# Two-layer normalise-and-convolve on one core: statistics chain, ring fill and start of the next image's forward transform rearranged

**Profiler page.** The page is one execution under the profiler, slowest core; times in us unless marked ns, Lnnn a source line. Parts: engine busy times, 40 slices in busy tenths (PEclk is TensorE's granted clock), DMA queues, the critical chain, the costliest instruction groups (busy, mean ns, idle before and its releaser), DMA issues. The chain is left out here.

```text
span 3963.5 us, 100745 instructions
## 1 busy us (share of the span) xinstructions
PE 3713.5 (94%) x44214; PEld 2704.6 (68%) x44214; DVE 2480.3 (63%) x3911; ACT 1726.3 (44%) x2722; POOL 0.2 (0%) x4
## 2 busy tenths in 40 slices
PE   3799989999899999999899998999989999999989
PEld 2484579746796459955699456984679645895559
DVE  6754687447774397744976468754777439772296
ACT  3551267313672147611575025730367214761156
POOL 0000000000000000000000000000000000000000
PEclk9899989999999999999999999999999999999999
DMA  7876447754577447765478644775547754673334
GB/s 275 281 205 233 179 146 260 258 203 181 173 260 258 183 149 237 255 256 191 139 246 277 235 172 138 259 267 210 191 160 258 258 199 149 223 260 128 148 112 158
DMA packets 264898, 829.34 MB, mean 209 GB/s; under 512 B 31888, under 2 KB 35984, under 8 KB 240912
## 3 DMA queue, kind: packets, MB, share of 16 engines
q1 hardware_dynamic: 261904, 822.82, 60.2%
q10 hardware_dynamic: 2560, 0.08, 0.0%
HBM read 537.58 MB, written 285.21 MB: 208 GB/s over the span
## 5 line engine op out<-in xcount | busy, mean ns | idle before, releaser
L808 PE MATMUL banks<-image,arena 128*128 128x512 f16 (+1 forms) x6864 | 1336.2, 358 | 18.3 <-PEq L726 14.1
L808 PEld LDWEIGHTS banks<-image,arena 128*128 128x128 f16 x6864 | 673.9, 98 | 679.9 <-issue 22.6
L891 PE MATMUL banks<-taps_hi,arena 128*128 128x96 f16 (+2 forms) x9216 | 608.3, 205 | 56.8 <-DVE stage L1089 23.6
L966 DVE COPY image<-banks 128x512 f32<-128x512 f32 x120 | 83.0, 692 | 842.2 <-PE banks L808 842.2
L891 PEld LDWEIGHTS banks<-taps_hi,arena 128*128 128x128 f16 x9216 | 535.2, 100 | 66.0 <-issue 58.7
L926 ACT ACTIVATE image<-banks 128x512 f32<-128x512 f32 x120 | 71.7, 597 | 1144.3 <-PE banks L808 1144.3
L891 PE MATMUL banks<-taps_lo,arena 128*128 128x96 f16 (+2 forms) x4608 | 553.3, 205 | 4.8 <-issue 4.8
L582 PE MATMUL banks<-dct_scaled,transposed 128*128 128x128 f32 x4096 | 542.8, 276 | 2.6 <-DVE image L621 2.6
L1073 DVE TENSOR_TENSOR arena<-image,arena 128x512 f16<-128x512 f32 x512 | 353.8, 694 | 284.2 <-ACT image L949 284.0
L856 PE MATMUL banks<-transposed,idct_scaled 128*128 128x512 f32 x1024 | 520.3, 594 | 0.0
L582 PEld LDWEIGHTS banks<-dct_scaled,transposed 128*128 128x128 f32 x4096 | 498.6, 192 | 4.9 <-issue 4.9
(11 more groups left out here) (109 smaller groups left out, 4324.6 us busy)
## 6 DMA issues: line engine op xcount, KB each, us to landing
image<-in_x SPq DMA_DIRECT2D x256, 512.0 KB, 6.2
arena<-a_split SPq DMA_DIRECT2D x256, 512.0 KB, 4.7
x_transposed<-transposed SPq DMA_DIRECT2D x512, 256.0 KB, 4.5
out<-stage SPq DMA_DIRECT2D x240, 512.0 KB, 4.2
arena<-x_transposed SPq DMA_DIRECT2D x72, 1024.0 KB, 4.8
stage<-in_x SPq DMA_DIRECT2D x28, 2048.0 KB, 7.7
transposed<-in_x SPq DMA_DIRECT2D x28, 2048.0 KB, 7.7
stage<-x_transposed SPq DMA_DIRECT2D x56, 1024.0 KB, 4.9
```

The lines of the kernel that those rows point to most:

```text
L808: last = nc.tensor.matmul(bank, a_ring[:, k % 2, c, w_part, o * P:(o + 1) * P], Z16[:, part, c, x_part, k, :], start=(c == 0 and w_part == ...
L891: nc.tensor.matmul(banks[r][:, at * C:(at + hi - lo) * C], h_ring[:, g % HSLOTS, s, u, at_row:at_row + P], t_part[:, r, lo * C:hi * C], st ...
```

**Timings so far.**

| what | us |
|---|---|
| time, median of 3 runs | 3966.94 (3959.45 to 3973.39) |
| the profiled execution's own time | 3965.28 |
| its span in the trace | 3963.5 |
| PE busy (share of span) | 3713.5 (94%) |
| DVE busy | 2480.3 (63%) |
| ACT busy | 1726.3 (44%) |
| mean granted TensorE clock | 0.976 |

**Computes.**

```python
# layer 0: group norm, then per channel-frequency k a 512x512 matrix over the rows
x = x + conv0(gn(x), weight)      # Xhat = x . M ; Chat[k] = Ahat[k] @ Xhat[k] ; out = Chat . M  (M: 16-point DCT)
# layer 1: group norm, then a 3x3 convolution with 16 -> 16 channels
x = x + conv2d(gn(x), filters) + bias

def gn(v, G=8, eps=1e-5):         # statistics over rows, columns and the 2 channels of a group
    g = v.reshape(B, H, W, G, C // G)
    m, s = g.mean((1, 2, 4)), g.var((1, 2, 4))
    return ((g - m) / sqrt(s + eps)).reshape(v.shape)
```

**Patch.** The program that turns the next image's statistics into `x_negmean` and `dct_r` leaves the convolution and is done inside the inverse transform, at given groups; as its small matmuls write the last of the eight banks, the inverse transform's products use three banks instead of four. For the groups 2 to 11 of the ring VectorE now normalises in place, two groups ahead, and ScalarE only copies the result to fp16; groups 0, 1 and from 12 on are done as before. The forward transform of the next image starts at step 4 instead of step 6, so that six groups instead of ten are left in the last step, and the stores of transposed groups around the loads of the first matrices are counted accordingly.

```diff
-F_AT = 6
+F_AT = 4
+B_BANKS = 3
+X_MEANS_AT, X_MOMENTS_AT, X_ROOTS_AT, X_SCALES_AT = 8, 16, 28, 36
+DVE_FIRST = range(2, 12)
...
                     if following is not None:
                         for k in range(2):
-                            for _ in range(2):
+                            for _ in range(min(2, NG // 2 - kept)):
                                 keep(sp, kept)
                                 kept += 1
                             reach(sp, c_product, STEPS)
...
# TensorE, inverse transform
-                        if g >= 4:
-                            reach(pe, b_sum, g - 3)
-                        nc.tensor.matmul(ps[:, AHEAD + g % 4, :], idct_s[:, :], xt[:, g % XTS, :],
+                        if g >= B_BANKS:
+                            reach(pe, b_sum, g - B_BANKS + 1)
+                        if following is not None:
+                            if g == X_MEANS_AT:
+                                x_means_pe(pe)
+                            if g == X_MOMENTS_AT:
+                                x_variances_pe(pe)
+                        nc.tensor.matmul(ps[:, AHEAD + g % B_BANKS, :], idct_s[:, :], xt[:, g % XTS, :],
...
# TensorE, convolution
-                                if n == 1:
-                                    reach(pe, y_dve, Y_TAPS + 1)
-                                    x_means_pe(pe)
-                                if n == 3:
-                                    x_variances_pe(pe)
                                 if n == F_AT:
                                     reach(pe, x_dve, X_DONE)
+                                    reach(pe, y_dve, Y_ALL)
...
# ScalarE
                     for g in range(NG):
+                        if following is not None and g == X_ROOTS_AT:
+                            x_roots_act(act)
...
+                            if g in DVE_FIRST:
+                                reach(act, c_first, g - DVE_FIRST.start + 1)
+                                nc.scalar.activation(split_of(g, 0), image_of(g), ACT.Copy).then_inc(c_norm, 1)
+                                continue
...
-                            if n == 4:
-                                x_roots_act(act)
...
# VectorE, inverse transform (after group g's residual sum and group g-1's statistics)
+                        if following is not None:
+                            if g == X_MEANS_AT + 4:
+                                x_moments(dve, tx)
+                            if g == X_MOMENTS_AT + 4:
+                                x_scales(dve, tx)
+                            if g == X_SCALES_AT:
+                                x_matrix(dve, tx)      # the last four operations of the old x_scales
...
# VectorE, convolution
                             for g in range(done, split_goal(n)):
+                                if g + 2 in DVE_FIRST:
+                                    nc.vector.tensor_scalar(image_of(g + 2), image_of(g + 2), h_scale, h_shift,
+                                                            ALU.mult, ALU.add).then_inc(c_first, 1)
                                 reach(dve, c_norm, g + 1)
...
-                                if n == 2:
-                                    x_moments(dve, tx)
-                                if n == 4:
-                                    x_scales(dve, tx)
```

More of the change, by code:

```diff
@@ L202, in build @@
         pads_zero = sem("pads_zero")
+        c_first = sem("c_first")
         c_norm, c_lo, c_product, c_out = (sem(n) for n in ("c_norm", "c_lo", "c_product", "c_out"))
@@ L298, in x_scales, with x_matrix @@
             assert t.n - t.before == X_VARIANCES
+        def x_matrix(dve, t):
             reach(dve, x_act, 1)
@@ L482, in _ @@
                 x_scales(dve, t)
+                x_matrix(dve, t)
         end_block()
@@ L699, in image_done @@
             add(STEPS, c_product, c_out)
+            add(len(DVE_FIRST), c_first)
             add(Y_ALL, y_dve)
@@ L986, in _ @@
                         reach(dve, restage_in[j % QUADS], RESTAGED * (j // QUADS + 1))
-                        nc.vector.tensor_tensor(image_of(g), ps[:, AHEAD + g % 4, :]
+                        nc.vector.tensor_tensor(image_of(g), ps[:, AHEAD + g % B_BANKS, :]
                                                 .rearrange("p (u h i) -> p u h i", u=2, h=HALVES),
@@ L1075, in _ @@
                             done = split_goal(n)
-                            if following is not None:
-                                if n == 2:
-                                    x_moments(dve, tx)
-                                if n == 4:
-                                    x_scales(dve, tx)
                             reach(dve, c_product, n + 1)
```

**Outcome.** The kernel needs nearly the same time, 0.29% more.

| what | before | after |
|---|---|---|
| time, median of 12 runs each, us | 3957.72 (3950.49 to 3973.39) | 3971.31 (3964.94 to 3976.27) |
| the profiled execution's own time, us | 3965.28 | 3976.27 |
| its span in the trace, us | 3963.5 | 3974.5 |
| PE busy, us | 3713.5 | 3707.0 |
| DVE busy, us | 2480.3 | 2495.1 |

The ratio of after to before is 1.0029, with a 95% interval of 1.0015 to 1.0042: the change makes the kernel slower by about 0.3%, some 12 us (the medians differ by 13.6).

A forecast was written before the change was run, and what follows sets the result against it. The prediction took TensorE to bound nearly everything. Per image, gains of 1 and 1.5 us less 0.5 us lost net 2 us, about 14 us over seven images, hence 3953 us, range 3928 to 3974 us.

The forecast's parts named there:

- the shorter tail: After the convolution: saves nothing by itself, as TensorE is busy 12.03 of 13 us and work only moves.
- strongest way to the other side: Tail: first matrix 2 to 3 us late, normalisation slow; 1.5 us longer per image, about 3978 us; chance of slower 0.12.
- Ring fill: Convolution's start: VectorE's pace 1.05 to 1.25 us per group instead of 1.41; 1 us gained per image at first eviction.
- Idle time filled by the earlier forward transform: First full convolution steps: two steps' forward work and the chain's removal fill part of 3.4 us idle; 1.5 us gained.
- the statistics chain taken out of the convolution: First convolution steps: some 2.8 us of VectorE work removed, counted within the 1.5 us gain from filled idle time.
- Inverse transform, 0.5 us lost: Inverse transform: the statistics chain falls to a VectorE with little slack there; 0.5 us lost.

**Why the prediction was wrong.**

The forecast was 3953 us, faster than before, with a range of 3928 to 3974 us. Measured were 3971.31 us, slower by 0.29% (0.15 to 0.42%). The direction does not hold. That the time lies in the range is luck: the forecast took 14 us off 3966.94 us, the median of the three runs of before that were known then, and twelve runs gave 3957.72. Counted from there the range would have ended at about 3965 us.

**Main cause.** After a convolution TensorE finishes the forward transform of the next image and then starts the mixing, for which the first matrix must have been loaded into the buffer that the convolution has just given up. In the kernel before and after the change alike, the first matrix has landed only 12.7 us after the convolution's end. Ten groups of forward transform kept TensorE away from it until 15.25 us; six would until 9.9. The tail ended at 12.8 us. TensorE stood 33.0 us over seven images until this load had landed, where before it stood 14.1 us for the change to the next image's program alone. With only the loads of the first two matrices issued ahead of the stores of the last three pairs of groups, the changed kernel took 3944.15 us instead of 3971.31, 0.34% faster than before (0.20 to 0.49%); with only the start put back to step 6 it took 3958.29 us, which cannot be told from before. In the kernel before, whose tail is long enough, an earlier load brings nothing: with one pair of groups stored first and then the loads issued it took 3957.62 us beside 3953.37.

**The step that failed.** The prediction put the shorter tail at nothing: TensorE is busy there for 12.03 of 13 us, so the work is only moved. For the work this is right, but it took for granted that the work is all that fixes the tail's length. The tail was also the cover for a transfer whose landing depends on the convolution's end and on the order of the issues, not on how many groups are left (12.6 to 12.8 us on average with six, eight or ten of them), and which had only 2.6 us to spare. Of the 5.3 us that were taken out of the tail, 2.7 came back as waiting; in place of nothing the term was 2.7 us lost per image, and 0.9 us of slower mixing behind it. The prediction did name this case, a first matrix that comes 2 to 3 us late, as its strongest way to the other side, but as an unlikely one that needed VectorE's slow end as well. The delay was sized rightly (12.8 less 9.9 is 2.9 us), but its chance was put too low: the landing time of 12.7 us could have been read from the trace of before and set against the 9.9 us. The price of that case, some 1.5 us per image, came near the measured one by another sum: VectorE was not slow, and the slower mixing, which was not counted, stood in its place.

**What the late load costs beyond the wait.** After the longer gap (3.7 to 5.8 us instead of 1.8 to 2.7) part of the next 48 mixing matmuls runs at half clock in seven images of seven instead of three. They take 7.2 us on average instead of 5.9, and mixing as a whole grew by 0.92 us per image. The prediction had no term for this. For the six images that both figures cover, the 48 products and the mixing as a whole grew by the same 1.02 us. With the loads issued first, mixing fell back to 167.13 us, beside 166.99 before.

**Ring fill, 1 us gained per image: right.** VectorE's pace fell from 1.41 to 1.06 us per group, inside the 1.05 to 1.25 that were estimated; its normalisation of 128 x 512 takes 541 ns. The Trainium skill, in "VectorE: DVE Perf Modes", section "What auto-detection actually checks", says that the engine doubles its rate for an operation with a single source when source and destination are both in SBUF and their shapes suit it. The trace is in line with it, without showing the rate itself: an operation of the same size that reads PSUM (the centring of the forward transform, with one scalar operand instead of two) takes 742 ns. The first eviction, counted from the convolution's first matmul, moved from 9.9 to 8.2 us, and that matmul came 0.46 us later behind the last operation of the serial chain; the gain is 1.2 us. It shows in the trace alone: with the start put back to step 6, where ring and chain are as changed, the time is the same as before within 0.15%.

**Idle time filled by the earlier forward transform, 1.5 us: about right.** From step 6 to step 4 the convolution grew by 3.7 us (193.78 to 197.51) for 5.3 us of added work, so 1.6 us were absorbed; with the loads issued first it grew by only 2.1. The other part of this term, the statistics chain taken out of the convolution, shows as 0.2 us at most: with the start at step 6 the convolution is 1.85 us shorter than before, and 1.64 of these lie ahead of the first eviction. These are single profiles, in which one image's convolution differs from another's by more than these terms (194.3 to 197.0 us before), and what ends the "issue" time in the first steps stays open.

**Inverse transform, 0.5 us lost: right.** From its first transpose to the start of the last aggregation of statistics it took 86.75 us instead of 86.31. Which part of this belongs to the three banks and which to the chain was not separated.

**The sum.** Per image the changes in the trace are +0.92 (mixing), +0.85 (inverse 0.44, later first split 0.4), +1.88 (convolution) and -2.62 (tail), together +1.03 where -2 was forecast. Had the tail shrunk by the full 5.3 us and mixing stayed, the sum would have been -2.6, close to the forecast; the kernel with the loads issued first is that case, and its 11 us below before (3944.15 beside 3955.04 us) stand beside the 14 us that were predicted.

**What to carry to other kernels.**

Before work is moved out of a stretch, ask what else that stretch covers: list the transfers issued in it, their landing counted from the event that releases them, and when the next stage wants them. The margin (here 15.25 less 12.7 us, and the tail shrank by 2.62) is the most that shortening can bring until the load itself moves. A load on the way to the next stage belongs ahead of stores in a shared queue, but only after checking whose buffers those stores give back: in the changed kernel, with six groups left, the reordering brought 27 us; in the kernel before, with ten, it cost 43, because two groups of the tail had to wait for buffers whose stores then stood behind the loads.

**What the runs showed of the hardware that was not expected.**

ScalarE's copy of 128 x 512 to fp16 without a scale and bias from memory takes 633 ns, the same with both takes 806 ns. The Trainium skill, in "ScalarE: Activation LUTs", section "What ACT_TABLE_LOAD costs", gives 186 ns plus 0.833 ns per element and about 93 ns for each such operand, which by its figures is an estimate of 613 and 799 ns; the trace agrees to about 20 ns.

The order of issues in the one queue mattered here at the same load on the DMA engines: with their share at about 0.9 in the tail of the changed kernel either way, the first of the two 512 KB halves landed 3.5 to 4.4 us after its issue when it went ahead of the stores, and 5.2 to 6.1 us after it behind them.
